# One gathered tile in 64 fetched row by row from SyncE's queue in a graph network's last two convolutions

## The diff under test

In the second and third convolution the first tile of one group in 16 (group 16m + 12, m from 1 to 12) is no longer gathered by GpSimd. SyncE reads its 128 indices into registers, eight in each step over 16 steps, and issues one DMA of one row for each, into a separate buffer `far`; the indices themselves are loaded at the layer's start onto one partition. ScalarE waits for the 128 rows, copies `far` into the ring's slot 0 in step 16m + 13, and TensorE waits for that copy in place of the gather. SyncE waits for the same copy before it writes the next tile's first row. SyncE, TensorE and ScalarE unroll their loops 16 times in these two layers instead of four, with 16 steps ahead of the loop and the last 16 peeled off. VectorE's code stays.

```diff
--- before.py
+++ after.py
@@ -46,12 +46,12 @@
 EXP_LIMIT = 30.0
 
 
-def run_steps(engine, step, count, lag, unroll, rounds=2):
+def run_steps(engine, step, count, lag, unroll, rounds=2, peeled=0):
 
 
     first = rounds * unroll
     assert lag <= first
-    stop = count - count % unroll
+    stop = count - count % unroll - peeled * unroll
     for s in range(first):
         step(s, s % unroll)
     with engine.Fori(first // unroll, stop // unroll) as i:
@@ -80,7 +80,13 @@
     UNIT = P * GROUP * SLOTS
     GROUPS = -(-E // UNIT) * SLOTS
     TILES = GROUPS * GROUP
-    FULL_TILES = -(-E // P)
+    SPELL = 16
+    FAR_GROUP = 12
+    FAR_START = FAR_GROUP + 1
+    FAR_TILES = GROUPS // SPELL - 1
+    FAR_SLOTS = (0,)
+    FAR_ROWS = P // SPELL
+    assert GROUPS % SPELL == 0 and FAR_GROUP % SLOTS == 0 and (FAR_TILES * SPELL + FAR_GROUP + 1) * GROUP * P <= E
     BLOCKS = -(-(TILES + GROUP * SLOTS) // P)
     COLS = BLOCKS * P
     HALVES = -(-BLOCKS // GROUP)
@@ -233,6 +239,7 @@
             "x_turned", "xt_copied", "pq_done", "q_taken", "left_ready", "p0_made", "rest_ready", "p1_made", "p2_made"))
         table_turned, table_copied, facts_turned = (sem(n) for n in ("table_turned", "table_copied", "facts_turned"))
         y_ready = [sem(f"y_ready{k}") for k in range(2)]
+        far_landed, far_known, far_copied = sem("far_landed"), sem("far_known"), sem("far_copied")
         chunk_stored = [sem(f"chunk_stored{k}") for k in range(3)]
         before_landed = [sem(f"before_landed{k}") for k in range(2)]
         skip_landed = [sem(f"skip_landed{k}") for k in range(2)]
@@ -754,9 +761,9 @@
         rel_flat = rel_tab.rearrange("t e -> (t e)")
         reset_flat = reset_tab.rearrange("t e -> (t e)")
 
-        def gather_rows(pool, table, reader_done):
-
-            def body(i):
+        def gather_rows(pool, table, reader_done, by_row=False):
+
+            def body(i, left_out=()):
                 for g in range(SLOTS):
                     pool.wait_ge(idx_ready, i * SLOTS + g + 1)
                     if later(i, 1):
@@ -764,14 +771,24 @@
                     stand(pool)
                     for t in range(g * GROUP, (g + 1) * GROUP):
                         n = edges_of(i * SLOTS * GROUP + t) if isinstance(i, int) else P
-                        if n:
+                        if n and t not in left_out:
                             pool.indirect_dma_start(rows[0:n, t, :], None, table,
                                                     bass.IndirectOffsetOnAxis(ap=idx_stage[0:n, t:t + 1], axis=0)
                                                     ).then_inc(row_landed[t], 16)
-            body(0)
-            with pool.Fori(1, GROUPS // SLOTS - 1) as i:
+            if not by_row:
+                body(0)
+                with pool.Fori(1, GROUPS // SLOTS - 1) as i:
+                    body(i)
+                body(GROUPS // SLOTS - 1)
+                return
+            far_body = FAR_GROUP // SLOTS
+            for i in range(SPELL // SLOTS):
                 body(i)
-            body(GROUPS // SLOTS - 1)
+            with pool.Fori(1, FAR_TILES) as m:
+                for b in range(SPELL // SLOTS):
+                    body(m * (SPELL // SLOTS) + b, FAR_SLOTS if b == far_body else ())
+            for b in range(SPELL // SLOTS):
+                body(FAR_TILES * (SPELL // SLOTS) + b, FAR_SLOTS if b == far_body else ())
 
         def edges_of(tile):
 
@@ -1178,7 +1195,17 @@
         v_mv = take([2, 2])
         v_sd = take([2, 1])
         key_in, key_at = take([COLS]), take([COLS])
+        far = take([P])
+        far_idx = take([FAR_TILES + 1, P], I32, 1)
         LEAD = 4
+
+        def far_tile(s, k):
+
+            at = (k + SPELL - FAR_START) % SPELL
+            if isinstance(s, int):
+                m = (s + SPELL - FAR_START) // SPELL
+                return at, m if 1 <= m <= FAR_TILES else None
+            return at, (s - k) // SPELL + (1 if k >= FAR_START else 0)
 
         def conv_sweep(layer):
 
@@ -1209,7 +1236,7 @@
             with nc.Block() as block:
                 @block.gpsimd
                 def _(pool):
-                    gather_rows(pool, table, z_done)
+                    gather_rows(pool, table, z_done, not first)
 
                 @block.sync
                 def _(sp):
@@ -1222,6 +1249,27 @@
                             for t, b in enumerate(tile_bases(SP, s)):
                                 sp.dma_start(fac_ring[:, k * GROUP + t, :], fac_tab[bass.ds(b, WINDOW), :]
                                              ).then_inc(side_landed[k], 16)
+                        if not first and active(s, 0, GROUPS):
+                            if isinstance(s, int) and s == 0:
+                                whole = FAR_TILES * SPELL * GROUP * P
+                                at = FAR_GROUP * GROUP * P
+                                sp.dma_start(far_idx[:, 0:FAR_TILES, :], src[0:whole].rearrange("(a m e) -> a m e", a=1, m=FAR_TILES)
+                                             [:, :, at:at + P]).then_inc(far_known, 16)
+                                sp.dma_start(far_idx[:, FAR_TILES, :], src[whole + at:whole + at + P].rearrange("(a e) -> a e", a=1)
+                                             ).then_inc(far_known, 16)
+                            at, m = far_tile(s, k)
+                            if m is not None:
+
+                                if isinstance(s, int) and at == 0 and m == 1:
+                                    sp.wait_ge(far_known, 32)
+                                _, nodes = nc.values_load_multi_w_load_instructions(
+                                    far_idx[0:1, bass.ds(m, 1), at * FAR_ROWS:(at + 1) * FAR_ROWS], engines=[SP], min_val=0, max_val=N - 1,
+                                    skip_runtime_bounds_check_because="an edge's source is a node")
+                                if at == 0 and (not isinstance(m, int) or m > 1):
+                                    sp.wait_ge(far_copied, m - 1)
+                                for r, v in enumerate(nodes):
+                                    e = at * FAR_ROWS + r
+                                    sp.dma_start(far[e:e + 1, :], table[bass.ds(v, 1), :]).then_inc(far_landed, 16)
                         if paired(s, k, 2):
                             q, _ = ring16(s, k, 2)
                             b = pair_base(SP, s - 2)
@@ -1244,7 +1292,7 @@
                                 sp.wait_ge(rows_stored[r], landed_before + 16)
                             sp.dma_start(out[bass.ds(b, P), :] if final else h_tabs[layer + 1][bass.ds(b, P), :],
                                          h_rows[:, q, :]).then_inc(rows_stored[q], 16)
-                    run_steps(sp, step, GROUPS, END, SLOTS, LEAD)
+                    run_steps(sp, step, GROUPS, END, *((SLOTS, LEAD) if first else (SPELL, 1, 1)))
                     for q in range(2):
                         sp.wait_ge(rows_stored[q], 16 * ((PAIRS + 1 - q) // 2))
 
@@ -1263,7 +1311,17 @@
                             if later(j, 2):
                                 pe.wait_ge(z_copied, j - 1)
                             for t in range(GROUP):
-                                rows_here(pe, j, slot, t)
+                                if first or slot or t not in FAR_SLOTS:
+                                    rows_here(pe, j, slot, t)
+                                else:
+                                    u = (k - 3) % SPELL // SLOTS
+                                    m = j // SPELL if isinstance(j, int) else (s - k) // SPELL
+                                    if u == FAR_GROUP // SLOTS and later(m, 1):
+                                        pe.wait_ge(far_copied, m)
+                                    else:
+                                        own = SPELL // SLOTS - 1
+                                        pe.wait_ge(row_landed[t], 16 * (u + 1) if isinstance(m, int) and not m else
+                                                   16 * (m * own + u + 2) if isinstance(m, int) else (s - k) * own + 16 * (u + 2))
                                 last = nc.tensor.matmul(banks[c][:, t * P:(t + 1) * P], rows[:, slot * GROUP + t, :],
                                                         onehot[:, c, t, :], start=(t == 0), stop=True, skip_group_check=True)
                             last.then_inc(z_done, 1)
@@ -1311,7 +1369,7 @@
                                 pe.wait_ge(before_landed[q], landed_before + 16)
                                 last = nc.tensor.transpose(banks[2][:, 0:P], before[:, q, :], ident[:, :])
                             last.then_inc(cluster_done, 2)
-                    run_steps(pe, step, GROUPS, 9, SLOTS, LEAD)
+                    run_steps(pe, step, GROUPS, 9, *((SLOTS, LEAD) if first else (SPELL, 1, 1)))
 
                 @block.scalar
                 def _(act):
@@ -1319,6 +1377,11 @@
```

(7 more changed lines are left out.)

## What the kernel has to compute

```python
def rgcn_conv(x, src, dst, etype, W, root, bias):      # x [6250,128], W [8,128,128]
    xw = jnp.einsum('nd,rdo->rno', x, W)
    seg = etype * n + dst
    counts = jax.ops.segment_sum(jnp.ones(src.shape), seg, num_segments=r * n)
    norm = 1.0 / jnp.maximum(counts[seg], 1.0)
    msg = xw[etype, src] * norm[:, None]
    agg = jax.ops.segment_sum(msg, dst, num_segments=n)
    return agg + x @ root + bias

res = x @ res_w + res_b
h = res + relu(rgcn_conv(x, ..., W1, root1, b1))
h = res + relu(rgcn_conv(h, ..., W2, root2, b2))
h = res + relu(rgcn_conv(h, ..., W3, root3, b3))
x = _layernorm(x + h)
```

## The kernel as it stood

| | |
|---|---|
| median of 3 runs | 4392.06 us |
| the profiled execution, its own time / span | 4387.31 / 4385.6 us |
| busy share: PE, PEld, DVE, ACT, POOL | 74%, 61%, 62%, 34%, 73% |
| mean granted TensorE clock | 0.783 |
| second convolution / third convolution, about | 2275 to 3318 us / 3319 to 4385 us |
| gathers of the three convolutions | 2493, busy 2364.4 us, mean 948 ns |
| ScalarE's 128x128 copy | 0.28 us |
| issue of a 64 KB load on SyncE's queue (L1230) | 0.33 us |
| median from issue to landing of the 64 KB stores on SyncE's queue | 2.1 us |

### Profiler output for the unedited kernel

One profiled execution on the slowest core, in us unless ns is written; L12 is line 12 of the kernel. 1 busy time (PEld: TensorE's weight loads), 2 busy tenths in 40 slices (PEclk: granted clock), 3 DMA queues, 4 the chain that ended last, 5 costly groups with the idle time before them and its releaser, 6 DMA issues. The chain is left out here.

```text
span 4385.6 us, 94946 instructions
## 1 busy us (share of the span) xinstructions
PE 3233.6 (74%) x18290; PEld 2672.1 (61%) x18290; DVE 2701.8 (62%) x10870; ACT 1492.3 (34%) x4298; POOL 3205.3 (73%) x3398
## 2 busy tenths in 40 slices
PE   5888888888577777777766777677776776777775
PEld 4656656666366666666656666666665665666665
DVE  5887888888766666666644444444444555555555
ACT  4766666776522222222221111111111222222221
POOL 5777777777377777777767777777776777777775
PEclk7887788887788878788777777877777778777777
DMA  6333333333222222222222222222222222222222
GB/s 171 99 98 98 98 97 98 97 97 97 56 69 69 70 69 69 70 69 70 69 55 66 65 66 66 65 66 65 66 65 59 72 72 72 72 72 72 72 72 59
DMA packets 367433, 336.61 MB, mean 77 GB/s; under 512 B 165833, under 2 KB 299925, under 8 KB 367382
## 3 DMA queue, kind: packets, MB, share of 16 engines
q0 software_dynamic: 106368, 217.81, 19.3%
q1 hardware_dynamic: 259636, 117.56, 10.3%
q10 hardware_dynamic: 1378, 0.69, 0.1%
HBM read 303.21 MB, written 32.45 MB: 77 GB/s over the span
## 5 line engine op out<-in xcount | busy, mean ns | idle before, releaser
L768 POOL DMA_INDIRECT rows<-h_tab,idx_stage x2493 | 2364.4, 948 | 809.6 <-issue 669.7
L1267 PE MATMUL bank<-arena,rows 128*128 128x128 f32 x4992 | 1099.8, 333 | 874.6 <-DMA rows<-h_tab,idx_stage 828.6
L1267 PEld LDWEIGHTS bank<-arena,rows 128*128 128x128 f32 x4992 | 791.3, 216 | 1137.1 <-DMA rows<-h_tab,idx_stage 998.9
L1289 PE MATMUL bank<-arena,w_all 128*128 128x128 f32 x4992 | 1013.0, 388 | 2.5 <-ACT arena L1329 2.5
L768 POOL DMA_INDIRECT rows<-q_tab,idx_stage x831 | 795.1, 957 | 259.3 <-issue 231.7
L1289 PEld LDWEIGHTS bank<-arena,w_all 128*128 128x128 f32 x4992 | 970.9, 298 | 6.1 <-ACT arena L1329 3.1
L787 ACT CAST idx_stage<-src_c 128x4 int32 (+1 forms) x832 | 158.9, 191 | 2372.5 <-PE bank L1267 2289.9
L1434 DVE TENSOR_TENSOR acc<-acc,bank 128x16 f32 x2496 | 429.9, 172 | 648.5 <-PE bank L1289 377.6
L1415 DVE TENSOR_SCALAR arena<-iota_row,arena 128x128 f32<-128x128 f32 x1664 | 484.9, 371 | 15.2
L1329 ACT COPY arena<-bank 128x512 f32<-128x512 f32 x624 | 360.8, 578 | 0.0
L900 PE MATMUL bank<-arena,w2m 128*128 128x512 f32 x416 | 311.7, 841 | 1.5 <-DVE arena L971 1.4
(11 more groups left out here) (203 smaller groups left out, 3845.3 us busy)
## 6 DMA issues: line engine op xcount, KB each, us to landing
rows<-h_tab,idx_stage POOLq DMA_INDIRECT x2493
arena<-reset_tab SPq DMA_DIRECT2D x104, 256.0 KB
arena<-h_tab SPq DMA_DIRECT2D x416, 64.0 KB
h_tab<-arena SPq DMA_DIRECT2D x209, 64.0 KB, 2.1
p_ring<-p_tab SPq DMA_DIRECT2D x832, 12.0 KB
arena<-fac_tab SPq DMA_DIRECT2D x832, 0.8 KB
rows<-q_tab,idx_stage POOLq DMA_INDIRECT x831
arena<-rel_tab SPq DMA_DIRECT2D x208, 48.0 KB
```

The costliest lines, as they stand in the source:

```text
L768: pool.indirect_dma_start(rows[0:n, t, :], None, table, bass.IndirectOffsetOnAxis(ap=idx_stage[0:n, t:t + 1], axis=0)).then_inc(row_landed ...
L1267: last = nc.tensor.matmul(banks[c][:, t * P:(t + 1) * P], rows[:, slot * GROUP + t, :], onehot[:, c, t, :], start=(t == 0), stop=True, ski ...
L1289: last = nc.tensor.matmul(banks[4 + q][:, 0:2 * GROUP * WINDOW].rearrange("p (t n) -> p t n", n=WINDOW), w_here[:, r * P:(r + 1) * P], z_s ...
```

## Expected

GpSimd's gathers bound the last two convolutions before; SyncE would after, with cycles of 90.4 and 98.4 us against 80.1. Eleven a layer cost 315 us, less about 40 us given back: 4665 us, range 4450 to 4740 us.

## Measured

The kernel now needs 15.1% more time.

The changed kernel takes 5055.09 us (median of 4 runs, 5052.99 to 5057.75) against 4392.76 us before: a ratio of 1.1506, 95% interval 1.1486 to 1.1526, or 662 us more. The forecast was 4665 us with a range of 4450 to 4740 us: the right direction, but the loss was 2.4 times the forecast one.

The account below looks back on a forecast made before the run.

Parts of the forecast that it names:

- the right direction: Whole kernel: slower, chance 0.81; faster had chance 0.15, within 0.2% had 0.04.
- GpSimd bounds before and 24 gathers are worth 30 us: Last two convolutions: GpSimd's gathers set the pace at 1.25 us a tile; 24 fewer would save 30 us.
- SyncE's free time of 3.9 and 3.4 us a step does not hold the new work: SyncE, second and third convolution: 4.4 us of new work a step makes its steps 5.5 and 6.0 us.
- A row fetch costs 0.50 us: SyncE's row fetches: 0.50 us from one to the next, so eight a step take 4.0 us.
- a single row gets no discount: SyncE's row fetches: one row issues no faster than the existing fetches with register addresses, 0.50 us each.
- Loading eight indices costs 0.4 us: SyncE, each step: loading eight indices into registers adds about 0.4 us.
- The hand-over of the single buffer, into which the fetched rows land, costs 2.4 us a cycle: Buffer `far`, each 16-step cycle: SyncE waits some 2.1 us for the last row and 0.3 us for ScalarE's copy.
- The terms together: Cycles of 16 steps: 90.4 and 98.4 us instead of 80.1; eleven a layer cost 315 us over before.
- About 40 us given back by SyncE's lead at each layer's start and by duties inside its waits: SyncE: a lead of some three steps at each layer's start and duties partly inside waits return about 40 us.

## Afterwards

### Why the direction was right and the size wrong

**The main cause: SyncE became the engine that sets the pace, and two thirds of the loss come from the alignment of its index loads.** A step of SyncE takes 6.4 us in the second convolution, where GpSimd needs 5.0 us for its four gathers. With one plain DMA in place of a tile's 16 index loads and 128 row fetches, and all the rest of the change kept, the kernel took 4361 us, so nothing costs time but these instructions and the length that they give SyncE's loop. Fourteen unused words ahead of the index table, which moved its start from two words past a multiple of eight to a multiple of 16 words, cut each load of eight indices from 1.84 to 0.70 us (medians of the second convolution) and the kernel from 5055 to 4616 us. So 439 of the 662 us are the misaligned table, and 223 us are what the loads, the fetches and their loop cost with the table aligned (the padded and the shifted kernel ran once each, but moves of 439 and 427 us are far beyond the few us by which runs of one kernel differ). Shifting an aligned table in a tensor of its own by two words brought 1.84 us and 5050 us back.

- **GpSimd bounds before and 24 gathers are worth 30 us: right.** The plain-DMA kernel is 31 us under before (4361.0 against 4391.9 us), and its cycle of 78.8 us is 63 gathers of 1.25 us.
- **SyncE's free time of 3.9 and 3.4 us a step does not hold the new work: right.** The trace after shows no wait on SyncE in 900 us of the second convolution. TensorE waits 607 us in that convolution for the 128-row loads that SyncE issues late, and GpSimd for the indices that ScalarE stages once TensorE is done. None of the engines that show the waits is at fault.
- **A row fetch costs 0.50 us: too high.** It was priced by fetches of 16 rows of 48 bytes. A fetch of one row issues in 0.228 us against 0.316 us, and one follows the other in 0.417 us. This made the cycle 16 x 8 x 0.083 = 11 us shorter than forecast. The step that a single row gets no discount was wrong.
- **Loading eight indices costs 0.4 us: this is the term that failed.** The forecast named no row for it; the nearest, a load of four in the first convolution, took 0.298 us, and where the new table begins was not asked. The load took 1.84 us in the second convolution and 1.67 us in the third, so 16 x 1.44 = 23 us and 16 x 1.27 = 20 us of each cycle were missing, about 480 us over 22 cycles. The profile before had no load from a misaligned address, but the table's offset can be summed up from the list of buffers carved ahead of it.
- **The hand-over of the single buffer, into which the fetched rows land, costs 2.4 us a cycle: wrong, and made good by luck.** A wait of 2.1 us for the last row and 0.3 us for the copy was put into each cycle. The copy started 1.2 us after the last fetch was issued, and SyncE, busy with its store and its next index load, came to the next tile's first row 2.4 us or more after the copy had ended. In its place stands a cost that the forecast did not have: SyncE is idle for 2.4 to 2.9 us at each jump back of its long loop, against 0.2 us with the fetches and loads taken out. The two are of one size, so the sum hardly moved. Why the jump of the long loop is slow stays open.
- **The terms together:** the cycles were forecast as 90.4 and 98.4 us and are 106.1 and 113.3 us. The load and the fetch account for 12 and 10 of these 16 and 15 us. Of the rest, eight loads of one value a cycle that now stand right behind row fetches explain 1.4 us (0.45 us each, behind a DMA of 128 rows 0.28 us); the remainder is not taken apart. With the table aligned the cycles are 87.9 and 95.2 us, and the kernel's 4616 us would lie inside the forecast range; as a load of eight still took 0.70 us there and a fetch less than forecast, that too is errors that cancel.
- **About 40 us given back by SyncE's lead at each layer's start and by duties inside its waits: not seen.** Eleven cycles a layer come to 651 of the 662 us by themselves, so outside them nothing was won back in sum.
- **Rivals that fell:** loops unrolled 16 times, with everything else as before, took 4390 us, ratio 1.000 (0.9991 to 1.0010), so unrolling by itself is no cause. All 128 one-row fetches with only two index loads a cycle took 4364 us, so the fetches don't disturb the gathers, and a long loop on SyncE costs nothing while it has slack; that run had also spared SyncE the address work of most fetches, 0.09 us each, so it is no proof for the loads alone. Two loads of four in place of one of eight took 5127 us, and the same table through a flat view 5050 us.

The Trainium skill, "Runtime: NRT & Kernel Launch", section "Instruction fetch mechanics", puts a register load, which that page's terms describe as one from HBM, at about 200 ns a register even in bulk. The misaligned loads here, from SBUF, come near that figure, 0.22 us a value for four and 0.21 to 0.23 us for eight; the aligned ones don't, eight in 0.53 to 0.70 us and four in 0.30 us. The Trainium skill, "DMA: Bandwidth & Descriptors", section "Latency and other measured facts", gives a `tensor_load` a floor of about 600 ns; here single values loaded in 0.28 us, so the measurement decides.

How far a table must be aligned for the quick load isn't settled. Loads that began 8 or 24 bytes past a multiple of 32 bytes of their tensor were slow; loads of eight that began on a multiple of 32 bytes, and loads of four from the kernel's own table `base_i` that began on any multiple of 16 bytes, were quick. So 16 bytes may do, but no run moved the new table to such a start. Why the slow form costs by the value stays open.

### What to carry to other kernels

Before work goes to an engine that idles, add up what it must issue in one step, register loads and address work included, and compare that with the step of the engine that bounds; SyncE's idle 3.9 of 5.0 us did not hold eight row fetches and their index load. Begin a table that is read into registers on a round address, a multiple of 16 words here: padding of 56 bytes was worth 439 us. Look at what the engine does between a loop's last instruction and its first: the jump back cost 2.4 us or more once the body held 128 fetches. When an engine waits for a DMA, look whether the transfer was slow or was issued late, and on which queue.

### What was not expected of the hardware

- A load of registers on SyncE from a table that begins 8 bytes past a multiple of 32 bytes of its tensor costs some 0.22 us a value (0.87 to 1.04 us for four, 1.67 to 1.84 us for eight); from a round start eight cost 0.70 us in the second convolution and 0.53 us in the third (medians, padded kernel), four 0.30 us.
- A load of registers right behind one-row fetches takes 0.17 us longer than right behind a load of 128 rows: a single value 0.45 against 0.28 us (medians, changed kernel), four misaligned ones 1.04 against 0.87 us. Eight aligned indices take 0.70 us behind the fetches and 0.52 us behind a load of 128 rows.
- The jump back of SyncE's loop takes 2.4 to 2.9 us until the next instruction with 128 row fetches in the body (changed kernel), and 0.2 us without them (plain-DMA kernel), both unrolled 16 times.
- The issue of a DMA of one row of 512 bytes takes 0.228 us, one of 16 rows of 48 bytes 0.316 us, one of 128 rows of 512 bytes 0.33 to 0.38 us. Fetches follow each other in 0.42 us when each address is worked out anew and in 0.33 us when its register is kept.
- 3,072 one-row DMAs on SyncE's queue left GpSimd's gathers at 950 ns.
